# Vision tower on one core: the second group's first tiles and the first quad's start in a new order

## The chip, the cores and the metric

The kernel runs on one core of a Trainium2 chip, in fp32. The metric is the device time of one execution in microseconds (us). TensorE multiplies matrices into PSUM banks, VectorE (DVE), ScalarE (ACT) and GpSimd (POOL) work on elements, SyncE (SP) issues DMAs, and ScalarE issues some too.

## What is computed

64 images of 224 x 224 x 3 are cut into 14 x 14 patches of 16 x 16 x 3 pixels, so 196 tokens an image, and each patch is embedded in 192 channels. Two residual blocks follow, the first a mixing of tokens by circulant softmax weights, the second a soft mixture of 8 experts with 4 slots each:

```python
h = tok(x, W, b)                                  # (64, 196, 192)
h = h + attn(layernorm(h), W_A, W_V, W_proj, b_proj)
h = h + ffn(layernorm(h), slot_params, scale, W_down, b_down, W_up, b_up)
# attn: z = x @ W_A per head (12), z_star = softmax over the tokens,
#       out_i = sum_j z_star[(j - i) mod N] / N * V_j, then W_proj
# ffn:  Xn, slots L2-normalised; dispatch softmax over tokens, combine softmax over 32 slots
#       (named D and C), gelu between W_down and W_up
```

## The kernel before

**Tiles.** A group is 128 rows of patches (an image has 14 such rows), and there are 7 groups. A row has 14 patches across, so a group is 14 tiles (GRID = 14), one for each patch column, 98 tiles in all. Of a tile n, `turn(n)` on VectorE transposes 128 x 768 pixels from x_raw into x_t (L673), `embed(n)` on TensorE multiplies them with w_tok (12 matmuls in the trace, L951), and `rows(n)` on VectorE adds the bias and puts the result into h_rows (L686). x_raw has two buffers, one for the left half of the columns and one for the right (half 0, 1 for group 0, half 2, 3 for group 1); a load of one half is 16 DMAs of 168 KB by SP (L379), and the transpose of its first tile waits until all 16 have landed. x_t has three buffers, so `turn(n)` waits for `embed(n - 3)`. The first group's tiles use two PSUM banks in turn (HB and V); from tile 14 on all use HB, so `embed(n)` waits for `rows(n - 1)`.

**Constants.** ScalarE issues, behind its share of the first pixels, three DMAs that count on s_const: pack (all small constants and transform tables), w_v (96 partitions) and w_p (97 partitions, L652). VectorE then squares the slot parameters (`square_slots`, L846 and L848), splits w_v, w_p and the inverse transform into high and low parts (`split_weights`, L840 and L843), and scales the slots (`scale_slots`, L853 to L860), for which POOL takes a power (L485).

**Quads.** Behind the embedding the work goes by quads of 4 images, 16 in all. When group 0 is done, SP and ScalarE copy its rows with DMAs into h, laid out by image (`move_h`, L364). For a quad, VectorE takes statistics (`norm_stats`, L694) and moments (`norm_moments`, L701 to L715), POOL a power -1/2 (`rstd`, L425), VectorE the shift (`norm_shift`, L720), ScalarE the normed images (L500), and POOL the sums and differences of the halves of the tokens (L433, L434). TensorE makes the forward transform of each image (`forward`), ScalarE copies it out (`spectra`), and TensorE makes the head products of the four (`heads`), transposes them (`turn_heads`, L1000) and brings them back to tokens (`head_tokens`). VectorE takes the maximum (`head_max`, L725), ScalarE the exponential, VectorE the norm (`head_norm`, L729 and L731), and TensorE transposes that (`turn_soft`, L1013).

**What sets the order.** Every engine has its own list, written out by hand: a prologue, then `step(s)` for s from -1 on. A step holds the later parts of quads s and s - 1, the start of quad s + 1 as described above, and up to 7 tiles. Engines meet by semaphores alone, and each works through its list in order, so a wait holds what is behind it. In the prologue TensorE embeds tiles 0 to 16, and VectorE, when group 0 is done, waits for s_const, does the three constant parts and then tiles 14 to 16. Step -1 holds tiles 17 to 23 and the start of quad 0. SP's list has the load of half 2 (after 7 transposes), four moves of quad 0, the load of half 3, more moves, and the load of half 4, which waits for 21 transposes; ScalarE issues eight moves (four of quad 0, four of quad 1).

Of the kernel before, what the change touches and what calls it, by code (L numbers as in the profile page):

```python
# [17 lines left out]
GRID = SIDE // PATCH  # L18
# [10 lines left out]
QI = 4  # L29
QUADS = IMAGES // QI  # L30
# [13 lines left out]
LEAD = 3  # L44
# [126 lines left out]
def build(nc, x, tok_b, pack, w_v_in, w_p_in, w_tok_in, out):  # L171
    ctx = ExitStack()
    with ctx:
# [487 lines left out]
        def _(dve):  # L661
            def turn(n):

                j = n % GRID
                s, w = j // HT, j % HT
                if n < GRID:
                    for chunk, (half, a0, a1) in enumerate(CHUNKS):
                        if (half, a0) == (s, w):
                            dve.wait_ge(s_x_first[chunk], 16 * 16)
                elif w == 0:  # L670
                    dve.wait_ge(s_x[s], 256 * (n // GRID))
                after(dve, s_tok, n - XT + 1)
                nc.vector.transpose(x_t[n % XT][:, :, :, :].rearrange("p c u t -> p u c t"),  # L673
                                    x_raw[s][:, :, :, w * PIX:(w + 1) * PIX]).then_inc(s_turn, 1)

            def rows(n):
                g, j = n // GRID, n % GRID
                dve.wait_ge(s_tok, n + 1)
                if j == 0 and g > 2:
                    for quad in range(QUADS):  # L680
                        if LAST[quad] == g - 2:
                            dve.wait_ge(s_h[quad % 3], moved(quad))
                    dve.wait_ge(s_he[g % 2], moved_early(g - 2))
                src = (HB, V)[n % 2] if n < GRID else HB
                dst = first_rows if g == 0 else h_rows[g % 2]
                nc.vector.tensor_tensor(dst[:, j, :], src[:, 0:DIM], b_tok[:, :], ALU.add).then_inc(s_rows, 1)  # L686
# [150 lines left out]
            def split_weights():  # L837
                whole = ((w_v, w_v_parts), (w_p, w_p_parts), (inv, inv_parts))
                for w, (hi, _) in whole:
                    nc.vector.tensor_copy(hi[...], w).then_inc(s_parts, 1)  # L840
                dve.wait_ge(s_parts, 3)
                for w, (hi, lo) in whole:
                    nc.vector.tensor_tensor(lo[...], w, hi[...].bitcast(F32), ALU.subtract).then_inc(s_parts, 1)  # L843

            def square_slots():
                nc.vector.tensor_tensor(slots_sq[:, :, :], slots, slots, ALU.mult).then_inc(s_ready, 1)  # L846
                dve.wait_ge(s_ready, 1)
                nc.vector.tensor_reduce(slot_norm[:, 0], slots_sq[:, :, :].rearrange("p s (n m) -> p s m n", m=NP),  # L848
                                        AX.X, ALU.add).then_inc(s_ready, 1)

            def scale_slots():
                dve.wait_ge(s_ready, 3)
                nc.vector.tensor_scalar(slot_norm[:, 2], slot_norm[:, 1], L2_EPS, None, ALU.add).then_inc(s_ready, 1)  # L853
                dve.wait_ge(s_ready, 4)
                nc.vector.reciprocal(slot_norm[:, 3], slot_norm[:, 2]).then_inc(s_ready, 1)
                dve.wait_ge(s_ready, 5)
                nc.vector.tensor_scalar(slot_norm[:, 0], slot_norm[:, 3], scale_c, None, ALU.mult).then_inc(s_ready, 1)
                dve.wait_ge(s_ready, 6)
                for s in range(2):
                    last = nc.vector.tensor_tensor(slots_n[:, s, :].rearrange("p (n m) -> p n m", m=NP),  # L860
                                                   slots[:, s, :].rearrange("p (n m) -> p n m", m=NP),
                                                   slot_norm[:, 0, s, :].unsqueeze(1).to_broadcast([CH, NE, NP]),
                                                   ALU.mult)
                last.then_inc(s_ready, 1)

            def step(s):
# [59 lines left out]
                on(head_norm, s + 1)  # L926
                tile(rows, 6)

            turn(0)
            turn(1)  # L930
            dve.wait_ge(s_embed, N_FIRST)
            for n in range(GRID):
                if n + 2 < GRID:
                    turn(n + 2)
                rows(n)
            dve.wait_ge(s_const, N_CONST)
            square_slots()
            split_weights()
            scale_slots()
            turn(GRID)  # L940
            for n in range(GRID, GRID + LEAD):
                if n + 1 < GRID + LEAD:
                    turn(n + 1)
                rows(n)
            for s in range(-1, QUADS + 2):
                step(s)

        @block.tensor
        def _(pe):
# [9 lines left out]
            def embed(n):  # L959
                first = n < GRID  # L960
                after(pe, s_rows, n - 1 if first else n)
                pe.wait_ge(s_turn, n + 1)
                dst = (HB, V)[n % 2] if first else HB
                for k in range(KQ):
                    last = mm(dst[:, 0:DIM], x_t[n % XT][:, k, :, :], w_tok[:, k, :],
                              start=(k == 0), stop=(k == KQ - 1))
                last.then_inc(s_tok, 1)
# [7 lines left out]
            def forward(k, i):  # L975
                b = k * QI + i
                pe.wait_ge(s_sd, b + 1)
                if i >= 2:
                    pe.wait_ge(s_spec, b - 1)
                elif i == 0:  # L980
                    after(pe, s_coef, k)
                dst = A[i % 2][0:CH, 0:2 * TOK].rearrange("p (s c k) -> p s c k", s=2, c=2)
                for s in range(2):
                    for e in range(2):
                        last = mm(dst[:, s, :, e * QTR:(e + 1) * QTR], sumdif[i][:, e, s * CH:(s + 1) * CH],
                                  fwd[:, e, :])
                last.then_inc(s_A, 1)

            def heads(k):
                pe.wait_ge(s_spec, k * QI + QI)  # L990
                for i in range(QI):
                    for s in range(2):
                        last = mm(A[0][32 * i:32 * i + 32, 0:TOK], w_a[:, s, :], spec[i][:, s, :],
                                  start=(s == 0), stop=(s == 1))
                last.then_inc(s_zp, 1)

            def turn_heads(k):
                pe.wait_ge(s_zh, k + 1)
                for c in range(2):
                    last = nc.tensor.transpose(A[1][0:HALF, c * 128:(c + 1) * 128], zh[:, c * HALF:(c + 1) * HALF],  # L1000
                                               ident)
                last.then_inc(s_zp, 1)
# [158 lines left out]
            def step(s):  # L1161
# [52 lines left out]
                on(head_tokens, s + 1)  # L1214
                tile(6)

            pe.wait_ge(s_embed, N_FIRST)
            for n in range(GRID + LEAD):
                embed(n)
            pe.wait_ge(s_const, N_CONST)  # L1220
            for s in range(-1, QUADS + 2):
                step(s)


# [35 lines left out]
```

## Time and profile before

| | |
|---|---|
| median of 3 timed runs | 706.57 us (703.64 to 708.98) |
| profiled execution | 703.2 us |
| its span, first to last instruction | 701.4 us |
| TensorE matmul, share of the span busy | 91% |
| VectorE, ScalarE, POOL, share busy | 72%, 53%, 42% |
| granted TensorE clock, mean | 0.974 of full |

The profile is of one execution. Times in it count from the span's start. A chain of waits leads back from the last instruction to what released each step. Busy shares are means over stages with different limits, so a change in one stage is to be read from that stage. PE is TensorE's matmul queue, PEld its weight loads, SPq and ACTq the issuing of DMAs by SP and ScalarE; q1 and q10 are the DMA queues of SP and ScalarE.

### The profile page before, as it was taken

To read this page: it belongs to the slowest core of one execution; us is meant where nothing else is said; L and a number is where in the kernel's file an instruction comes from. 1 tells how busy PE (TensorE), PEld (TensorE's weight loads), DVE (VectorE), ACT (ScalarE), POOL (GpSimd) and SP (SyncE) were. 2 spreads that over 40 slices of the span, in tenths; PEclk is the share of its full clock that TensorE was granted. 3 is DMA by queue.
4 is the path that set the end of the run, shared out by engine and by line. 5 is a ranking of instruction groups with operands and counts; after the bars stand their busy time and mean duration, and the time that the engine had idled before them with its cause. 6 is when DMAs were issued, how large, how long until landed. Compare 5 with 4: busy or idle time off the path is not lost.

```text
span 701.4 us, 16978 instructions
## 1 busy us (share of the span) xinstructions
PE 640.4 (91%) x6440; PEld 594.0 (85%) x6440; DVE 507.1 (72%) x1393; ACT 368.5 (53%) x880; POOL 291.6 (42%) x297
## 2 busy tenths in 40 slices
PE   3947999999999999999999999999998898989874
PEld 3946899999999998989999999999997888888752
DVE  2645397869788877978887969788876858585732
ACT  0000443656556565757565656556566757575442
POOL 0010372735454462737361734454463727272210
PEclk9979999999999999999999999999999999999975
DMA  9967727261827254027155361820202020000011
GB/s 242 277 156 160 159 61 155 62 120 41 174 66 159 66 126 97 13 66 163 37 107 120 84 125 38 180 68 2 61 11 68 4 62 10 22 17 16 20 35 35
DMA packets 64044, 61.12 MB, mean 87 GB/s; under 512 B 5531, under 2 KB 63708, under 8 KB 63836
## 3 DMA queue, kind: packets, MB, share of 16 engines
q1 hardware_dynamic: 57874, 54.47, 34.9%
q10 hardware_dynamic: 6090, 5.57, 3.0%
q8 instruction: 52, 0.85, 0.5%
q14 instruction: 28, 0.23, 0.1%
HBM read 40.75 MB, written 9.63 MB: 72 GB/s over the span
## 4 chain that ended last, share of the span: by engine, by line
PE 64%; issue 13%; POOL 7%; DVE 5%; DMA 4%; ACT 4%; ACTq 2%; DVEq 0%; POOLq 0%
PE bank L951 59%; DMA xn<-in_w_p 4%; POOL spec_lo L442 2%; ACTq L355 2%; POOL sm L454 2%; PE bank L1080 2%; POOL sm L425 1%; DVE c_n L815 1%; POOL u_spec L449 1%; DVE u_spec_lo L749 1%; ACT xln L500 1%; DVE sm L720 1%; PE bank L1120 1%; ACT xn L556 1%; PE bank L1126 0%
## 5 line engine op out<-in xcount | busy, mean ns | idle before, releaser
L951 PE MATMUL bank<-w_tok,x_t 128*128 128x192 f32 x1320 | 240.3, 334 | 25.7 <-DVE x_t L673 23.9
L951 PEld LDWEIGHTS bank<-w_tok,x_t 128*128 128x128 f32 x1320 | 218.3, 194 | 34.4 <-issue 17.6
L449 POOL TENSOR_TENSOR u_spec<-v_own,v_cross 98x384 f32<-98x384 f32 x64 | 64.3, 1005 | 115.6 <-DVE v_cross L742 115.6
L454 POOL TENSOR_TENSOR sm<-sm,halves 98x16 f32<-98x16 f32 x16 | 46.6, 2911 | 135.2 <-DVE sm L781 135.2
L673 DVE STREAM_TRANSPOSE x_t<-x_raw 128x768 f32<-128x768 f32 x98 | 93.0, 961 | 10.8 <-DMA x_raw<-in_x 10.8
L442 POOL TENSOR_TENSOR spec_lo<-spec,spec_hi 96x392 fp32r<-96x392 f32 x64 | 74.3, 1161 | 18.5 <-ACT spec_hi L511 18.5
L951 PE MATMUL bank<-w_p_hi,mix_t_hi 96*98 96x192 f32 (+1 forms) x256 | 66.8, 261 | 6.1 <-DVE mix_t_lo L755 6.1
L686 DVE TENSOR_TENSOR h_rows<-bank,b_tok 128x192 f32<-128x192 f32 x98 | 34.2, 349 | 49.6 <-PE bank L951 49.6
L951 PE MATMUL bank<-w_v_hi,spec_hi 96*98 96x192 f32 x256 | 69.2, 270 | 0.0
L951 PE MATMUL bank<-inv_hi,u_spec_hi 98*96 98x196 f32 x256 | 68.4, 267 | 0.1
L556 ACT ACTIVATE xn<-h_rows,sm 98x192 f32<-98x192 f32 x128 | 61.1, 541 | 8.8 <-DVE sm L791 8.8
L951 PE MATMUL bank<-w_p_hi,mix_t_lo 96*98 96x192 f32 x256 | 65.0, 254 | 0.0
L951 PE MATMUL bank<-inv_hi,u_spec_lo 98*96 98x196 f32 x256 | 64.8, 253 | 0.0
L951 PE MATMUL bank<-inv_lo,u_spec_hi 98*96 98x196 f32 x256 | 64.8, 253 | 0.0
L951 PE MATMUL bank<-w_v_hi,spec_lo 96*98 96x192 f32 x256 | 64.6, 253 | 0.0
L951 PE MATMUL bank<-w_v_lo,spec_hi 96*98 96x192 f32 x256 | 64.5, 252 | 0.0
L951 PE MATMUL bank<-w_p_lo,mix_t_hi 96*98 96x192 f32 (+1 forms) x256 | 64.4, 252 | 0.0
L500 ACT ACTIVATE xln<-h,sm 98x192 f32<-98x192 f32 x128 | 59.5, 537 | 5.1 <-DVE sm L720 5.1
L765 DVE TENSOR_TENSOR h_rows<-bank,h 98x384 f32<-98x384 f32 x64 | 34.9, 545 | 30.3 <-PE bank L951 30.2
L951 PE MATMUL bank<-pack,sumdif 98*96 98x98 f32 x512 | 55.7, 251 | 0.7 <-POOL sumdif L434 0.6
L433 POOL TENSOR_TENSOR sumdif<-xln 98x192 f32<-98x192 f32 x64 | 40.6, 634 | 29.5 <-ACT xln L500 29.5
L951 PEld LDWEIGHTS bank<-pack,sumdif 98*96 98x96 f32 x512 | 49.4, 163 | 3.4 <-POOL sumdif L434 2.1
(121 smaller groups left out, 1440.4 us busy)
## 6 DMA issues: line engine op xcount, KB each, us to landing
x_raw<-in_x SPq DMA_DIRECT2D x192, 168.0 KB, 5.4
out<-h_rows SPq DMA_DIRECT2D x32, 294.0 KB
h<-h_rows SPq DMA_DIRECT2D x114, 73.5 KB
x_raw<-in_x SPq DMA_DIRECT2D x16, 96.0 KB, 7.2
x_raw<-in_x ACTq DMA_DIRECT2D x16, 96.0 KB, 7.6
pack<-in_pack ACTq DMA_DIRECT2D x1, 1198.0 KB
x_raw<-in_x SPq DMA_DIRECT2D x16, 72.0 KB, 6.1
x_raw<-in_x ACTq DMA_DIRECT2D x16, 72.0 KB, 6.5
```

Of the source, the lines that this page charges most:

```text
L355: engine.dma_start(x_raw[s][BLK * a:BLK * a + BLK, u, :, a0 * PIX:a1 * PIX], part[a, :, :, a0 * PIX:a1 * PIX]).then_inc(s_x_first[chunk], 16)
L433: nc.gpsimd.tensor_tensor(sumdif[i][:, 0, :], a[:, 0, :], a[:, 1, :], ALU.add)
L442: nc.gpsimd.tensor_tensor(lo[:, :, :], spec[i][:, :, :], hi[:, :, :].bitcast(F32), ALU.subtract).then_inc(s_spec_lo, 1)
L449: nc.gpsimd.tensor_tensor(u_spec[i % 2][:, :, :], v_own[i % 2][:, :, :], v_cross[i % 2][:, :, :], ALU.add).then_inc(s_u, 1)
L454: nc.gpsimd.tensor_tensor(sm2[:, 5:7, :, :], sm2[:, 2:4, :, :], halves[0:HALF, :, :, :], ALU.pow).then_inc(s_root, 1)
L500: last = nc.scalar.activation(xln[i][:, c, :], h[k % 3][:, c, i, :], ACT.Identity, bias=sm[:, 4, c, i:i + 1], scale=sm[:, 1, c, i:i + 1])
L556: last = nc.scalar.activation(xn[:, i, c, :], h1[:, c, q * QI + i, :], ACT.Identity, bias=sm2[:, 4, c, i:i + 1], scale=sm2[:, 1, c, i:i + 1])
L673: nc.vector.transpose(x_t[n % XT][:, :, :, :].rearrange("p c u t -> p u c t"), x_raw[s][:, :, :, w * PIX:(w + 1) * PIX]).then_inc(s_turn, 1)
L686: nc.vector.tensor_tensor(dst[:, j, :], src[:, 0:DIM], b_tok[:, :], ALU.add).then_inc(s_rows, 1)
L765: nc.vector.tensor_tensor(h1[:, :, q * QI + i, :], J[0:HALF, 0:2 * DIM].rearrange("p (c d) -> p c d", c=2), h[k % 3][:, :, i, :], ALU.add) ...
L951: return nc.tensor.matmul(dst, lhsT, rhs, start=start, stop=stop, **kw)
L1080: last = nc.tensor.transpose(F[i % 2][0:CH, at:at + HALF], xn[:, i, c, s * CH:(s + 1) * CH], ident[0:HALF, 0:HALF])
```

## The change

On VectorE and TensorE the end of the prologue and step -1 are replaced by a function `first_step` with an order of its own, for tiles 14 to 23 and the start of quad 0; the loop then begins with step 0. The lists of ScalarE, POOL and SP are the same. On VectorE the transposes of tiles 14 to 17 stand ahead of the wait for the constants, the weights are split behind tile 18, and the quad's start is spread between tiles. On TensorE the transforms come after 5 tiles instead of 7, with tiles between them.

```diff
@@ VectorE
+            def first_step():
+
+                n = GRID
+                turn(n)
+                turn(n + 1)
+                rows(n)
+                turn(n + 2)
+                rows(n + 1)
+                turn(n + 3)
+                dve.wait_ge(s_const, N_CONST)
+                square_slots()
+                for i in range(QI):
+                    norm_stats(0, i)
+                rows(n + 2)
+                norm_moments(0)
+                turn(n + 4)
+                rows(n + 3)
+                norm_shift(0)
+                turn(n + 5)
+                rows(n + 4)
+                scale_slots()
+                split_weights()
+                turn(n + 6)
+                rows(n + 5)
+                rows(n + 6)
+                turn(n + 7)
+                head_max(0)
+                rows(n + 7)
+                turn(n + 8)
+                head_norm(0)
+                rows(n + 8)
+                turn(n + 9)
+                rows(n + 9)
...
-            dve.wait_ge(s_const, N_CONST)
-            square_slots()
-            split_weights()
-            scale_slots()
-            turn(GRID)
-            for n in range(GRID, GRID + LEAD):
-                if n + 1 < GRID + LEAD:
-                    turn(n + 1)
-                rows(n)
-            for s in range(-1, QUADS + 2):
+            first_step()
+            for s in range(QUADS + 2):
                 step(s)
@@ TensorE
+            def first_step():
+                for n in range(GRID, GRID + 5):
+                    embed(n)
+                pe.wait_ge(s_const, N_CONST)
+                forward(0, 0)
+                forward(0, 1)
+                embed(GRID + 5)
+                forward(0, 2)
+                forward(0, 3)
+                embed(GRID + 6)
+                heads(0)
+                turn_heads(0)
+                embed(GRID + 7)
+                head_tokens(0)
+                embed(GRID + 8)
+                embed(GRID + 9)
+
             pe.wait_ge(s_embed, N_FIRST)
-            for n in range(GRID + LEAD):
+            for n in range(GRID):
                 embed(n)
-            pe.wait_ge(s_const, N_CONST)
-            for s in range(-1, QUADS + 2):
+            first_step()
+            for s in range(QUADS + 2):
                 step(s)
```

VectorE's list behind the last bias sums of group 0, in the kernel before. L846 and L848 are the squares, L840 and L843 the splits, L853 to L860 the scaling, L673 a tile's transpose.

```order
L686 TENSOR_TENSOR h_rows<-bank,b_tok 128x192 x3
L846 TENSOR_TENSOR slots_sq<-pack 96x64
L848 TENSOR_REDUCE slot_norm<-slots_sq 96x8
L840 CAST w_v_hi<-xn 96x384
L840 CAST w_p_hi<-xn 97x384
L840 CAST inv_hi<-pack 98x392
L843 TENSOR_TENSOR w_v_lo<-xn,w_v_hi 96x384
L843 TENSOR_TENSOR w_p_lo<-xn,w_p_hi 97x384
L843 TENSOR_TENSOR inv_lo<-pack,inv_hi 98x392
```

The same place in the changed kernel, where L694 is the statistics of quad 0.

```order
L686 TENSOR_TENSOR h_rows<-bank,b_tok 128x192 x3
L673 STREAM_TRANSPOSE x_t<-x_raw 128x4x6x32 x2
L686 TENSOR_TENSOR h_rows<-bank,b_tok 128x192
L673 STREAM_TRANSPOSE x_t<-x_raw 128x4x6x32
L686 TENSOR_TENSOR h_rows<-bank,b_tok 128x192
L673 STREAM_TRANSPOSE x_t<-x_raw 128x4x6x32
L846 TENSOR_TENSOR slots_sq<-pack 96x64
L848 TENSOR_REDUCE slot_norm<-slots_sq 96x8
L694 BN_STATS st<-h 98x6 x8
L686 TENSOR_TENSOR h_rows<-bank,b_tok 128x192
```

Four transposes and two bias sums now stand ahead of the squares, and the statistics ahead of the third bias sum.

VectorE's list around the softmax of the heads (L725, L729, L731) as it changes, the last four tiles of the stretch.

```order
+L673 STREAM_TRANSPOSE x_t<-x_raw 128x4x6x32
+L725 TENSOR_REDUCE z_m<-bank 128x1
+L686 TENSOR_TENSOR h_rows<-bank,b_tok 128x192
+L673 STREAM_TRANSPOSE x_t<-x_raw 128x4x6x32
+L729 RECIPROCAL z_m<-z_m 128x1
+L731 TENSOR_SCALAR z_n<-z_e,z_m 128x196
+L686 TENSOR_TENSOR h_rows<-bank,b_tok 128x192
+L673 STREAM_TRANSPOSE x_t<-x_raw 128x4x6x32
 L686 TENSOR_TENSOR h_rows<-bank,b_tok 128x192
```

The maximum stands now ahead of the bias sum of tile 21 and the transpose of tile 22, and the transpose of tile 23 behind the bias sum of tile 22; before, both transposes stood ahead of the maximum.

TensorE's list from its start, first of the kernel before: sumdif is the input of the forward transforms, spec that of the head products, zh and zh_t those of their transpose and of the token product, z_n that of the last transpose of the stretch.

```order
L951 MATMUL bank<-w_tok,x_t 128x192 x126
L951 MATMUL bank<-pack,sumdif 96x2x49 x16
L951 MATMUL bank<-w_tok,x_t 128x192 x6
L951 MATMUL bank<-spec,pack 32x196 x8
L951 MATMUL bank<-w_tok,x_t 128x192 x6
L1000 MATMUL bank<-pack,zh 98x128 x2
L951 MATMUL bank<-pack,zh_t 128x196 x2
L951 MATMUL bank<-w_tok,x_t 128x192 x6
L1013 MATMUL bank<-pack,z_n 98x128 x2
```

The same of the changed kernel.

```order
L977 MATMUL bank<-w_tok,x_t 128x192 x114
L977 MATMUL bank<-pack,sumdif 96x2x49 x8
L977 MATMUL bank<-w_tok,x_t 128x192 x6
L977 MATMUL bank<-pack,sumdif 96x2x49 x8
L977 MATMUL bank<-w_tok,x_t 128x192 x6
L977 MATMUL bank<-spec,pack 32x196 x8
L1026 MATMUL bank<-pack,zh 98x128 x2
L977 MATMUL bank<-w_tok,x_t 128x192 x6
L977 MATMUL bank<-pack,zh_t 128x196 x2
L977 MATMUL bank<-w_tok,x_t 128x192 x12
L1039 MATMUL bank<-pack,z_n 98x128 x2
```

Six rows of this list are one tile. The transforms start after 19 tiles instead of 21, two tiles stand between them and the head products, and nothing stands now between the head products and their transpose.

## Rows read from the trace of the kernel before

**Rows 1.** The page's first line.

```profile
span 701.4 us, 16978 instructions
```

**Rows 2.** The chain of waits from 0 to 130 us: start, us, what.

```profile
18.46 27.18 DMA xn<-in_w_p
...
50.46 3.73 PE bank L951 x12
```

**Rows 3.** Busy time by stretch, with the granted clock (PEclk).

```profile
core 0: us, PE busy (x) PEld busy (x) DVE busy (x) ACT busy (x) POOL busy (x), PEclk, DMA share, GB/s
40.00:45.00 5.00, 1.28 (x8) 0.98 (x7) 0.36 (x1) 0.00 (x0) 0.00 (x0) 0.83 0.32 69
50.40:85.10 34.70, 28.51 (x174) 25.18 (x175) 14.72 (x37) 9.41 (x21) 8.04 (x11) 0.95 0.80 175
```

**Rows 4.** DMAs: issues to landing, the issuing queues, x_raw's last load, packets 42 to 43 us.

```profile
x_raw<-in_x SPq DMA_DIRECT2D x192, 168.0 KB, 5.4
...
23.08 11.14 SPq L379 DMA_DIRECT2D x_raw<-in_x  x16
41.70 4.26 SPq L364 DMA_DIRECT2D h<-h_rows  x4
...
41.70 10.12 ACTq L364 DMA_DIRECT2D h<-h_rows  x8
...
L379 SPq DMA_DIRECT2D x_raw<-in_x x1: 1560/1560/1560, 32.7 to 32.7; - x1
...
DMA to landing us min/median/max: 15.2/15.2/15.2
...
q10 hardware_dynamic: 9, 0.01, 3.7%
q1 hardware_dynamic: 9, 0.01, 3.1%
```

**Rows 5.** Order of time, 46 to 67 us: start, us, engine, line, what [idle before <-releaser].

```profile
46.09 0.34 DVE L840 CAST w_v_hi<-xn 96x384 fp32r<-96x384 f32 x1
...
47.96 0.56 DVE L843 TENSOR_TENSOR inv_lo<-pack,inv_hi 98x392 fp32r<-98x392 f32 x1
...
49.34 1.83 DVE L673 STREAM_TRANSPOSE x_t<-x_raw 128x768 f32<-128x768 f32 x2
...
50.46 3.72 PE L951 MATMUL bank<-w_tok,x_t 128*128 128x192 f32 x12 [9.18 <-DVE x_t L673]
...
54.63 2.22 PE L951 MATMUL bank<-w_tok,x_t 128*128 128x192 f32 x12 [0.45 <-DVE h_rows L686]
...
57.30 2.22 PE L951 MATMUL bank<-w_tok,x_t 128*128 128x192 f32 x12 [0.45 <-DVE h_rows L686]
...
60.94 2.19 PE L951 MATMUL bank<-w_tok,x_t 128*128 128x192 f32 x12 [1.43 <-DVE x_t L673]
...
63.44 2.17 DVE L694 BATCH_NORM_STATS2 st<-h 98x6 f32<-98x192 f32 x8
...
66.81 0.17 DVE L715 SCALAR_TENSOR_TENSOR sm<-sm 98x8 f32<-98x8 f32 x1
```

**Rows 6.** Order of time, 67 to 86 us.

```profile
67.06 1.65 POOL L425 TENSOR_TENSOR sm<-sm,neg_halves 98x8 f32<-98x8 f32 x1 [18.85 <-DVE sm L715]
...
72.54 0.92 PE L951 MATMUL bank<-pack,sumdif 98*96 98x98 f32 x8
...
73.64 0.92 PE L951 MATMUL bank<-pack,sumdif 98*96 98x98 f32 x8 [0.18 <-POOL sumdif L434]
...
76.60 2.14 PE L951 MATMUL bank<-w_tok,x_t 128*128 128x192 f32 x12
...
78.67 0.89 PE L951 MATMUL bank<-spec,pack 96*32 96x196 f32 x16
...
83.35 0.36 DVE L725 TENSOR_REDUCE z_m<-bank 128x1 f32<-128x196 f32 x1 [1.25 <-PE bank L951]
...
85.11 0.38 PE L1013 MATMUL bank<-pack,z_n 128*98 128x128 f32 x2
```

## The prediction

> **What bounds the kernel now.** The whole run takes 701.4 us by the profile [rows 1]. I read the chain of waits first, then the table of stretches, then the two DMA queues, then the order of time from 41 to 86 us; the change touches nothing outside that stretch, and behind it TensorE sets the pace. Numbers here are us from the span's start.
>
> The chain shows the hole that the change aims at. A DMA issued at 18.46 (w_p, the last of the three that s_const counts) ends 27.18 later, at 45.64, and TensorE starts its next work at 50.46 [rows 2]. The table of stretches has TensorE busy for 1.28 of the 5.00 us from 40 to 45, with the granted clock at 0.83 in the mean, and for 28.51 of the 34.70 us from 50.4 to 85.1 with the clock at 0.95 [rows 3]. So there are two pools of lost time: the hole of 9.2 us before tile 14 (41.3 to 50.46), and 6.2 us of waits among the ten tiles and the first quad's start. tile 14 takes 3.72 us at the low level (1.2 GHz), tile 15 takes 2.22 at the high one (2.4 GHz), so the hole costs 1.5 us beside itself [rows 5].
>
> **What else is late in the hole.** Tile 14 needs x_raw half 2, and the old order hides when that came in, since the transpose of tile 14 stands behind the weight splits. The usual load of x_raw lands 5.4 us after its issue; by that, the last of the sixteen, issued at 32.7, would be there at 38.1. But for this very load the trace gives 15.2 us: 32.7 + 15.2 = 47.9 [rows 4]. That is later than w_p's 45.64. From 42 to 43 us each of the two queues moves 9 packets for 3.7% and 3.1% of the sixteen engines: under one engine's share of 6.25% [rows 4]. The load of w_p and the rest of x_raw drip through what must be one DMA engine, while the others are empty. The change touches neither queue, so I take 47.9 for the moment at which the new order can begin.
>
> The Trainium skill (DMA: Bandwidth & Descriptors, "Why a DMA increments its semaphore by 16 and not by 1") says that a transfer is cut over the largest number of engines up to 16 that divides its slowest dimension, which leaves w_p with its 97 partitions on one engine; the same page ("Queues, rings and completion order") has each engine take turns between queues. This speaks against the change: without it the start would be 41.6, with it the queue behind that engine is late whatever VectorE does. The trace agrees with it (3.7% and 3.1%).
>
> **The change part by part.** It adds and removes no arithmetic. Counted by milestones of TensorE, with durations of the old trace:
>
> 1. The start. The squares, splits and scales go from ahead of tile 14's transpose. They ran from 45.66 to 49.34; the splits alone are 46.09 to 48.5 [rows 5]. Now the transpose starts at 47.9, and TensorE 1.1 us later as before (49.34 to 50.46), at 49.0. Gain 1.5. The hole is still 7.7 us, so the clock is down again, and tile 14 takes 3.72 as before.
> 2. Tiles 15 and 16 follow as before by 4.17 and 2.67 us (50.46, 54.63, 57.30): 53.2 and 55.8, the latter done at 58.0. In VectorE's queue the squares (0.5) and the eight statistics (2.17 [rows 5]) stand now behind the transpose of tile 17 and ahead of tile 16's bias sum. Transpose 17 ends at 56.6, so they last until 59.1, and bias sum 16, wanted at 58.0, comes 1.1 late. Tile 17, which has one bank with 16, starts at 59.5; it was 60.94. There it had stood behind a transpose put after the bias sum, 1.4 us, so the two orders lose about the same. Gain so far 1.4. Tile 18 at 62.1, done at 64.3.
> 3. The norm chain. Its last VectorE step (L715) started at 66.81 and the first forward transform at 72.54, 5.7 us later, through POOL's power (1.65), the shift, ScalarE's table load and first norm, and POOL's sums [rows 5, 6]. In the new order L715 comes at 60.0, so the transform can start at 65.7. That is 6.8 earlier, but two tiles fewer are done by then (14 to 18, not 14 to 20), worth 2 x 2.66 = 5.3 us at the old rate. TensorE waits 1.4 us for it (64.3 to 65.7). Gain 6.8 - 5.3 = 1.5.
> 4. Tiles between transforms. Transforms come 1.1 apart (72.54, 73.64) where the sums set them and take 0.8 of the queue: 65.7, 66.8. Tile 19 at 67.6, transforms 2 and 3 at 69.6 and 70.3, tile 20 at 71.1, the head products at 73.1, with 2.0 for a tile as from 76.60 to 78.67 [rows 6]. The splits (2.4) and scales (0.9) run on VectorE from 64.6 to 68.0 beside this; transpose 20 ends at 68.8, before it is wanted. They cost nothing here. Old time of the head products: 78.67, with eight tiles done (14 to 21). New: 73.1, with seven (14 to 20). Less one tile of 2.0, the gain has become 5.6 - 2.0 = 3.6. This is the good part: no bank is handed over bare here.
> 5. The softmax. The turn of the heads no longer has a tile between it and ScalarE's copy: heads 0.9, copy 0.3 and handovers put it at 74.4, some 0.5 of waiting. Tile 21 at 74.7, the token product at 76.7, done at 77.6. Then VectorE has the maximum (0.36 [rows 6]) ahead of bias sum 21 and of transpose 22: 77.7, 78.0, 78.2 to 79.2, so tile 22 starts at 79.4 though TensorE was free at 77.5: a wait of 1.9. Bias sum 22 at 81.6 stands ahead of transpose 23 (81.9 to 82.9): tile 23 at 83.0, a wait of 1.65. Before, tiles 22 and 23 had their transposes ready and waited 0.5 together. These give back 0.5 + 1.9 + 1.65 - 0.5 = 3.6.
> 6. Step 0 begins with the transpose of z_n on TensorE: 83.0 + 2.0 = 85.0, against 85.11 [rows 6].
>
> Sum: 3.6 - 3.6 = 0.0, with 0.1 either way from rounding. From step 0 on both kernels issue the same, and nothing that step 0 needs is later: the splits end at 68.0 and are wanted at 85, and the loads of group 2 wait for 21 transposes, 70.0 before and 68.8 now, so they start about 1 us earlier.
>
> **Costs that the old trace does not show.** The first is how the x_raw landing moves: below 47.9 the change gains one for one (tile 14 could start as early as 42.7), above it loses one for one. The second is when the first quad's h has landed. Its pieces are issued from 41.7 on: four by SP until 46.0, and ScalarE's eight, of which four are of this quad, over 10.12 us, so until 46.8 [rows 4]. With the 5.4 us of a usual load they are there by about 52, with 15.2 at 62. Statistics want them at 57.0 now and wanted them at 63.44 before, without a wait [rows 5]. So the cost lies between 0 and 6.4; I take 0, being nearest to the usual load and to an engine that w_p has left at 45.64.
>
> **The profiled run** took 703.2 us around its span of 701.4, and the three timed ones 703.64 to 708.98 with a median of 706.57. The zero is put on that median, with the tenth of rounding up: 706.7. About 1% (7 us) is what a measurement of this kernel can tell from no change.
>
> **Rivals.**
> A. The first x_raw is in early, as its usual 5.4 us would have it, and the change does what it says. TensorE would start at 42.7 instead of 49.0, 6.3 earlier, and the clock might stay up, 1.5 more: 7.8 at most. But h at about 52 then stops the statistics, which would want it at 49, some 3 us; left are 4 to 5, so 702. For it: all but a few packets of the load had moved by 41. Against it: the landing at 47.9, and a semaphore counts only whole transfers. Chance 0.13.
> B. The statistics wait for h. They stand ahead of bias sum 16 now, and with them TensorE's next tile and everything behind. The price is one for one from 57.0 on: h at 60 makes 709.7, and 6.4 at most makes 713.1. For it: four h pieces share the engines with the load of half 3. Against it: they are short and w_p is gone. Chance 0.12.
> C. VectorE's queue between the tiles is worse or better than counted (2 us of waits from the order of maximum, bias sum and transpose, steps 2 and 5): 704.7 or 708.7, both no change by measurement. Chance 0.15, split evenly.
> The forecast, no difference within 1.5 us, has the remaining 0.60.
>
> **How the numbers follow.** A alone reaches below -7 us only if h is early too: 0.04, with an odd gain elsewhere 0.06 faster by over 1%. B beyond 7 us, or x_raw later still, 0.05 slower. The rest, 0.89, is within 1%. The range takes A's 702 at the low end and B's 709.7 at the high end, with the runs' own scatter of 2 to 3 us about the median inside: 702 to 710.
>
> **What would show it.** In the new profile: VectorE idle from 41.7 until about 47.9, released by x_raw and no longer by w_p; TensorE's next work at 49.0; the first forward transform near 65.7; a wait of TensorE on the transposes of tiles 22 and 23 of 1.5 to 2 us each; and the z_n transpose at 85.0. Transpose 14 near 41.7 would make A right. An idle VectorE ahead of the first statistics, released by h, would make B right.

## The result and the profile after

The changed kernel takes 710.7 us in the median of 22 runs (707.35 to 713.61), the kernel before 706.8 us in 22 runs beside them (702.85 to 710.46): a ratio of 1.0058, with a 95% interval of 1.0038 to 1.0079. It is slower by 4 us where no difference was forecast. Of its profile the page shows this, first the span, then the granted clock in 40 slices, then the transposes of the tiles with their count, busy time, mean and the wait ahead of them:

```profile
span 710.0 us, 16979 instructions
...
PEclk9978899999999999999999999999999999999965
...
L673 DVE STREAM_TRANSPOSE x_t<-x_raw 128x768 f32<-128x768 f32 x98 | 93.3, 962 | 18.0 <-DMA x_raw<-in_x 18.0
```

The clock row has a slice of 7 for the hole (36 to 53 us) and two of 8 behind it, up to 89 us, where the kernel before had 0.95 in the mean from 50.4 to 85.1 [rows 3]. VectorE waits 18.0 us for x_raw in all, 11.1 of them ahead of its first tile; in the kernel before it is 10.8 in all. In order of time (start, us, engine, line, what, and in brackets the wait and who ended it), against [rows 5, 6]:

```profile
49.43 1.84 DVE L673 STREAM_TRANSPOSE x_t<-x_raw 128x768 f32<-128x768 f32 x2 [6.46 <-DMA x_raw<-in_x]
...
50.55 4.18 PE L977 MATMUL bank<-w_tok,x_t 128*128 128x192 f32 x12 [7.98 <-DVE x_t L673]
...
55.18 2.33 PE L977 MATMUL bank<-w_tok,x_t 128*128 128x192 f32 x12 [0.45 <-DVE h_rows L686]
...
59.11 2.16 DVE L694 BATCH_NORM_STATS2 st<-h 98x6 f32<-98x192 f32 x8
...
62.16 0.17 DVE L715 SCALAR_TENSOR_TENSOR sm<-sm 98x8 f32<-98x8 f32 x1
...
67.99 0.89 PE L977 MATMUL bank<-pack,sumdif 98*96 98x98 f32 x8 [1.52 <-POOL sumdif L434]
68.35 1.18 POOL L434 TENSOR_TENSOR sumdif<-xln 98x192 f32<-98x192 f32 x1
...
69.58 1.62 PE L977 MATMUL bank<-pack,sumdif 98*96 98x98 f32 x8 [0.70 <-POOL sumdif L434]
...
70.54 0.94 DVE L843 TENSOR_TENSOR w_p_lo<-xn,w_p_hi 97x384 fp32r<-97x384 f32 x1
...
71.00 4.09 PE L977 MATMUL bank<-w_tok,x_t 128*128 128x192 f32 x12
71.03 0.91 POOL L433 TENSOR_TENSOR sumdif<-xln 98x192 f32<-98x192 f32 x1
...
84.92 2.19 PE L977 MATMUL bank<-w_tok,x_t 128*128 128x192 f32 x12 [1.70 <-DVE x_t L673]
...
88.54 2.19 PE L977 MATMUL bank<-w_tok,x_t 128*128 128x192 f32 x12 [1.43 <-DVE x_t L673]
...
90.56 0.38 PE L1039 MATMUL bank<-pack,z_n 128*98 128x128 f32 x2
```

Tile 14's transpose waits for x_raw and not for w_p, as the prediction says. Group 0's last bias sum ended at 42.97 here and at 41.67 in the kernel before, so to compare I take 1.3 off every number: the transpose starts at 48.1 (forecast 47.9), tile 14 at 49.2 (49.0), L715 at 60.9 (60.0), the first transform at 66.7 (65.7). Tiles 22 and 23 wait 1.7 and 1.4 us for their transposes. But around the second transform something stands that no step had: transform 1 takes 1.62 us where transform 0 takes 0.89, and tile 19 takes 4.09. POOL's sum ahead of transform 1 (1.18) and VectorE's split (0.94, where a split took 0.56 before [rows 5]) are long too. The table of stretches gives the clock:

```profile
core 0: us, PE busy (x) PEld busy (x) DVE busy (x) ACT busy (x) POOL busy (x), PEclk, DMA share, GB/s
...
66.00:67.00 1.00, 0.47 (x3) 0.17 (x2) 0.49 (x2) 1.00 (x4) 0.29 (x1) 1.00 0.51 137
67.00:68.00 1.00, 0.01 (x1) 0.04 (x1) 0.90 (x4) 1.00 (x4) 1.00 (x3) 1.00 0.46 128
68.00:69.00 1.00, 0.88 (x8) 0.72 (x8) 1.00 (x4) 1.00 (x3) 1.00 (x2) 1.00 0.42 116
...
71.00:72.00 1.00, 1.00 (x5) 1.00 (x4) 1.00 (x2) 0.76 (x2) 1.00 (x3) 0.50 0.01 3
...
76.00:77.00 1.00, 1.00 (x13) 1.00 (x12) 0.00 (x0) 0.73 (x2) 0.00 (x0) 1.00 0.99 238
```

PEclk is 1.00 (2.4 GHz) until 69 and 0.50 (1.2 GHz) from there until 76. What TensorE did ahead of the fall is in the same rows: 0.47 us of work from 66 to 67 and 0.01 from 67 to 68, waiting for POOL's sums. Between the two transforms comes a second wait, of 0.70 us.

All stages can be read off one stretch, from the end of group 0's last bias sum to the z_n transpose with which step 0 begins. The rows below are from the profiles of both kernels and of the experiments (us; "14 to z_n" is from tile 14's transpose on, L1039 and its like):

| kernel | group 0 to 14 | 14 to z_n | sum | clock falls near 69 |
|---|---|---|---|---|
| before, three profiles | 7.67, 8.73, 7.80 | 35.8, 36.5, 36.0 | 43.4, 45.3, 43.8 | no |
| changed, first profile | 6.46 | 41.1 | 47.6 | yes |
| changed, three more | 6.90, 6.88, 7.01 | 37.9, 37.7, 37.8 | 44.8, 44.6, 44.8 | no |

The third profile of before and the fourth of the changed kernel are those of b_w12 and a_w12 below, whose edit lies behind this stretch. Group 0 itself ends at another time in each execution, 41.2 to 43.0 us in these profiles.

### The profile page after: what moved, and what is told of

The parts are those of the page before. It is cut to its first block, busy times and chain, and to the rows that moved or that the text cites. A ratio compares the mean times of both kernels' runs of the same rounds, so it can differ in the third digit from the quotient of the medians.

```text
span 710.0 us, 16979 instructions
## 1 busy us (share of the span) xinstructions
PE 647.0 (91%) x6440; PEld 600.9 (85%) x6440; DVE 508.9 (72%) x1393; ACT 368.2 (52%) x880; POOL 292.9 (41%) x297
## 4 chain that ended last, share of the span: by engine, by line
PE 74%; DVE 9%; issue 6%; ACT 3%; DMA 3%; POOL 3%; SPq 1%; ACTq 1%; DVEq 0%; POOLq 0%
PE bank L977 69%; DMA x_raw<-in_x 3%; PE bank L1106 2%; SPq L379 1%; DVE st L694 1%; DVE u_spec_lo L749 1%; POOL spec_lo L442 1%; POOL sm L454 1%; DVE x_t L673 1%; DVE c_n L815 1%; ACT xln L500 1%; DVE sm L720 1%; DVE mix_t_lo L755 1%; DVE v_cross L742 1%; PE bank L1146 1%
## 5 line engine op out<-in xcount | busy, mean ns | idle before, releaser
L977 PE MATMUL bank<-w_tok,x_t 128*128 128x192 f32 x1320 | 245.0, 339 | 26.1 <-DVE x_t L673 23.4
L977 PEld LDWEIGHTS bank<-w_tok,x_t 128*128 128x128 f32 x1320 | 222.7, 197 | 34.7 <-issue 14.7
L673 DVE STREAM_TRANSPOSE x_t<-x_raw 128x768 f32<-128x768 f32 x98 | 93.3, 962 | 18.0 <-DMA x_raw<-in_x 18.0
```

The lines of the kernel that those rows point to most:

```text
L977: return nc.tensor.matmul(dst, lhsT, rhs, start=start, stop=stop, **kw)
```

## The experiments

I set two theories against each other. CLOCK: waits around the transforms let the clock fall. PORT: VectorE's splits and POOL's sums hold each other up.

**a_warm: TensorE kept busy.** `warm(n)` issues n matmuls of w_tok with w_tok into a bank that is not in use yet (each of them is two in the trace).

```diff
+                warm(4)
                 forward(0, 0)
+                warm(2)
                 forward(0, 1)
```

> Changed kernel plus six matmuls on weights alone (into a bank not in use yet): four ahead of the first forward transform, two ahead of the second. Measured by the stretch from the end of group 0's last bias sum to the transpose of z_n, which is 43.4 us before (41.67 to 85.11) and 47.6 us in the changed kernel (42.97 to 90.56). Theory CLOCK (the waits of TensorE around the first two transforms let the granted clock fall for 6.8 us, and that is most of the loss): the clock stays high from 55 us on, tile 19 takes 2.2 instead of 4.1 us, the stretch shrinks by about 3 us to 44.6, the whole time by 2 to 3.5 us against the changed kernel. Theory PORT (VectorE's splits and POOL's sums slow each other when they run together, and that is most of the loss): the splits and sums keep their long times (0.9 us each), the stretch shrinks by under 1 us.

707.75 us in 12 runs, 1.0021 of before (0.9993 to 1.005). The clock stayed up, tile 19 took 2.14 us, and from tile 14 on it took 38.2 us, though the splits kept their 0.8 to 0.9 us. The stretch as a whole was 46.5 and not the 44.6 expected, because group 0 ended early in this execution (40.85) and x_raw came as late as ever (49.12), 8.3 us behind it. The run speaks for CLOCK, with 3 us by the medians.

**a_late: splits behind the sums.**

```diff
-                scale_slots()
-                split_weights()
                 turn(n + 6)
                 rows(n + 5)
+                scale_slots()
+                split_weights()
                 rows(n + 6)
```

> Changed kernel with scaling and splits moved from behind tile 18's bias sum to behind tile 19's, where POOL's sums are over. PORT: splits take 0.55 us and sums 0.59 again, transforms 1 to 3 come as soon as in the prediction, 1.1 us apart, and the stretch (47.6 us in the changed kernel) shrinks by 2 us or more, with the clock kept high because the wait between transforms 0 and 1 has gone. CLOCK: the wait of 1.5 us ahead of transform 0 stays, the clock falls as before at about 69 us, tile 19 still takes 4 us, and the stretch shrinks by under 1 us though splits and sums are fast again.

709.7 us in 12 runs, 1.0042 (1.0014 to 1.007). In its profile the order of time shows POOL's sum, tile 19, and the split,

```profile
68.42 0.59 POOL L434 TENSOR_TENSOR sumdif<-xln 98x192 f32<-98x192 f32 x1
...
68.91 3.63 PE L977 MATMUL bank<-w_tok,x_t 128*128 128x192 f32 x12
...
75.15 0.55 DVE L843 TENSOR_TENSOR w_p_lo<-xn,w_p_hi 97x384 fp32r<-97x384 f32 x1
```

and the table of stretches the clock:

```profile
67.00:68.00 1.00, 0.89 (x9) 0.72 (x9) 0.00 (x0) 1.00 (x3) 1.00 (x3) 1.00 0.62 168
68.00:69.00 1.00, 1.00 (x9) 1.00 (x10) 0.00 (x0) 0.97 (x3) 1.00 (x3) 0.76 1.06 250
69.00:71.00 2.00, 2.00 (x8) 2.00 (x8) 0.00 (x0) 0.86 (x2) 2.00 (x4) 0.50 1.11 198
71.00:72.00 1.00, 1.00 (x5) 1.00 (x4) 0.00 (x0) 0.00 (x0) 1.00 (x2) 0.54 1.08 227
```

Sum and split are short again, transforms 0 and 1 are 1.0 apart and not 1.6, and the clock falls all the same (3.63 for the tile). So the fall needs no slowed sum and no second wait: in this execution it came behind a wait of 1.5 us ahead of transform 0. It lasted 3.4 us here and 6.8 in the changed kernel. Neither theory had the size right: the stretch is 45.3, 2.3 less than in the changed kernel, which is PORT's number, but 0.9 of this is an earlier x_raw, and from tile 14 on it is 1.4 (39.7 against 41.1). PORT's slowing is real, and for the splits the Trainium skill (SBUF — State Buffer, "Who interferes with whom") has a rule: a VectorE instruction with two inputs in SBUF contends with a GpSimd instruction that reads SBUF. The trace agrees (0.94 against 0.55 for the split, 0.91 against 0.59 for the sum). How little it costs this path is shown by a_warm_late below.

**a_tail: the tail's waits.**

```diff
                 turn(n + 7)
-                head_max(0)
-                rows(n + 7)
                 turn(n + 8)
-                head_norm(0)
-                rows(n + 8)
+                rows(n + 7)
                 turn(n + 9)
+                head_max(0)
+                head_norm(0)
+                rows(n + 8)
                 rows(n + 9)
```

> Changed kernel with the transposes of tiles 22 and 23 ahead of the maximum and the norm on VectorE. By the count of step 5 in the prediction the waits of TensorE for these transposes (1.7 and 1.4 us in the trace) go, and the stretch shrinks by about 3 us (47.6 to 44.6), the whole time by 2.5 to 3.5 us. Rival: the wait only changes its name (the z_n transpose waits for VectorE's norm, as it is no longer ahead of two tiles) and the gain is under 1 us. The low clock at 69 us stays in both.

706.8 us, 0.9994 (0.9968 to 1.0021), 3.9 under the changed kernel. Tile 23 and the z_n transpose:

```profile
82.57 2.22 PE L977 MATMUL bank<-w_tok,x_t 128*128 128x192 f32 x12 [0.45 <-DVE h_rows L686]
84.63 0.38 PE L1039 MATMUL bank<-pack,z_n 128*98 128x128 f32 x2
```

From the fourth transform to z_n it took 11.7 us, against 14.5 in the changed kernel. So step 5's 3 us were counted rightly and could be had back. I had expected the low clock at 69 to stay. It did not come here, in the same order as in the first profile of the changed kernel up to there: this was the first sign that the fall is a chance.

**b_pad: w_p's load in the kernel before.**

```diff
-    w_p = np.zeros((CH + 1, 2, DIM), np.float32)
+    w_p = np.zeros((CH + 2, 2, DIM), np.float32)
...
-            act.dma_start(w_p, w_p_in).then_inc(s_const, 16)
+            act.dma_start(xn[0:CH + 2, 1, :, :], w_p_in).then_inc(s_const, 16)
```

> Kernel before, with w_p stored and loaded with 98 partitions (one row of zeros more) instead of 97. Theory ONE-ENGINE (97 partitions go through one DMA engine, and x_raw's half 2 is held behind it on that engine): s_const is complete before group 0 ends at 41.3, VectorE starts the squares at 41.7 instead of 45.7 with no wait, and tile 14's transpose starts at about 45.4 instead of 49.3 without waiting for x_raw: 3.5 to 4 us faster, more if the clock stays up. Rival (the DMA engines are just full and the last load in the queue is late whatever its shape): w_p lands a little earlier or not at all, under 1 us gained.

699.4 us in 6 runs, 0.9895 (0.9856 to 0.9934).

```profile
42.30 0.21 DVE L846 TENSOR_TENSOR slots_sq<-pack 96x64 f32<-96x64 f32 x1
...
45.98 1.82 DVE L673 STREAM_TRANSPOSE x_t<-x_raw 128x768 f32<-128x768 f32 x2
```

The squares start at 42.30 with no wait (the last bias sum ended at 42.39, and the two overlap), tile 14's transpose 3.6 us behind group 0 and not 7.7. ONE-ENGINE holds as against its rival: one row more, and both loads are in early. Which engines carried them no view of the trace shows. One partition more takes 4 us off by the trace; the 6.7 us of the medians are discussed under b_pad_w12.

**after_r2: the changed kernel again.**

> The changed kernel once more, unchanged, for a second profile. CLOCK: if the waits before transforms 0 and 1 are the cause, the granted clock falls again near 69 us and tile 19 takes 3.5 to 4.1 us; the stretch from the end of group 0 to the z_n transpose is 47 to 48 us (first profile 47.6). If the fall was a chance of that one execution, tile 19 takes 2.2 us and the stretch is 44 to 45 us.

One execution of 709.2 us. No fall: transforms 0 and 1, tile 19, and z_n.

```profile
67.65 0.89 PE L977 MATMUL bank<-pack,sumdif 98*96 98x98 f32 x8 [1.52 <-POOL sumdif L434]
...
69.24 0.92 PE L977 MATMUL bank<-pack,sumdif 98*96 98x98 f32 x8 [0.70 <-POOL sumdif L434]
...
70.00 2.14 PE L977 MATMUL bank<-w_tok,x_t 128*128 128x192 f32 x12
...
87.16 0.38 PE L1039 MATMUL bank<-pack,z_n 128*98 128x128 f32 x2
```

From transform 0 to z_n it took 19.5 us, against 22.6 in the first profile: the fall cost 3.1 us. Yet the run is only 2.6 us under the first. It starts step 0 at 87.16 and not at 90.56, 3.4 us earlier, loses 3.2 us in step 12, which took 37.2 in the first profile, and wins 2.4 behind the last z_n transpose. The z_n transposes of steps 12 and 13 are 35.51 us apart in the kernel before,

```profile
535.85 0.43 PE L1013 MATMUL bank<-pack,z_n 128*98 128x128 f32 x2 [1.56 <-DVE z_n L731]
...
571.36 0.38 PE L1013 MATMUL bank<-pack,z_n 128*98 128x128 f32 x2
```

and 40.40 here:

```profile
537.90 0.43 PE L1039 MATMUL bank<-pack,z_n 128*98 128x128 f32 x2 [1.56 <-DVE z_n L731]
...
578.30 0.38 PE L1039 MATMUL bank<-pack,z_n 128*98 128x128 f32 x2
```

All other steps agree within 0.05 us between these two profiles, but for the last. In step 12 the clock was low for 7 us:

```profile
538.00:539.00 1.00, 1.00 (x12) 1.00 (x13) 0.80 (x3) 0.63 (x2) 0.00 (x0) 1.00 0.34 79
539.00:546.00 7.00, 7.00 (x35) 6.88 (x33) 1.49 (x3) 2.76 (x8) 1.96 (x2) 0.51 0.37 91
546.00:548.00 2.00, 1.81 (x21) 1.61 (x19) 0.83 (x2) 1.86 (x5) 0.00 (x0) 1.00 0.39 123
```

There are no more tiles from step 12 on, and TensorE waits 1.56 us for z_n at its start.

**a_warm_late, a_old, a_warm_late_tail: combinations.** The first has the edits of a_warm and a_late, the third those and a_tail's. a_old puts `dve.wait_ge(s_const, N_CONST)`, squares, splits and scales back ahead of `turn(n)`.

> Changed kernel with both edits: the six extra matmuls ahead of transforms 0 and 1, and scales and splits behind tile 19's bias sum. CLOCK and PORT together: from tile 14's transpose to the z_n transpose it takes 37 to 37.5 us, as the prediction had counted (37.1), against 41.1 in the changed kernel and 38.2 with the extra matmuls alone; the whole time is 3 to 3.5 us under the changed kernel and within 1 us of the kernel before. If the loss has another part that neither names, it stays at 38 us or more.

> Changed kernel with the wait for the constants, the squares, splits and scales put back ahead of tile 14's transpose (the old place), everything behind in the new order. x_raw is late anyway, so this should cost only 49.3 - 47.9 = 1.5 us at the start, and the splits no longer run beside POOL's sums. PORT and CLOCK: from tile 14's transpose to z_n 37 to 38 us if the clock stays up, 40 if it falls; from the end of group 0 to z_n 44.7 to 47.7. Rival (the new place of the constants is worth its price): slower than the changed kernel by 1 us or more.

> The two edits of the run before and the transposes of tiles 22 and 23 ahead of the maximum. The three parts should add up: 37.2 - 2.9 = 34.3 us from tile 14's transpose to z_n, about 41 us from the end of group 0 (before: 43.4), and the whole time 2 to 3 us under the kernel before (0.996 to 0.997). If the gain of the tail edit came from the clock and not from the waits, only 1 us comes on top here.

a_warm_late: 708.1 us, 1.0033 (1.0007 to 1.0059), 38.4 us from tile 14 on where 37 to 37.5 were expected: a miss. Moving the splits gained nothing over a_warm alone; behind the fourth transform it took 15.1 us where a_warm took 14.5, so the splits cost there what they had cost beside the sums. a_old: 709.2 us, 1.0036 (1.0008 to 1.0064), which is not apart from the changed kernel. The rival, that the new place of the constants is worth 1 us or more, is not borne out. No profile of it is used, so it decides nothing between the theories. a_warm_late_tail: 705.0 us, 0.9984 (0.9955 to 1.0013) where 0.996 to 0.997 was expected, 35.1 from tile 14 on. The tail adds 3.3 us in the trace; the sum with the late splits falls short by 0.8.

**before_r2 and after_r3: more profiles.**

> The kernel before once more, unchanged, for a second profile. If the granted clock's falls beside a wait of TensorE are a chance that both kernels share, this one can show a fall in step 12 (35.51 us without, 37.2 to 40.4 with one in five of the profiles so far); between 54 and 85 us there is none, and the stretch from the end of group 0 to the z_n transpose is 43.4 us again.

> The changed kernel for a third profile. CHANCE (the fall near 69 us comes in some executions and not in others): the stretch is either 44.8 (as in the second profile) or 47 to 48 us (as in the first). From a mean of these and the 43.4 of before the changed kernel loses 1.4 to 4.2 us in this stretch.

The kernel before took 710.5 us in this execution: step 12 took 38.8 us, with a fall, step 14 took 37.1 and not 35.5, and w_p was 1 us later, 5.05 behind group 0. The stretch was 45.3, where I had expected 43.4 again. So the falls in step 12 are its own as well, and 13 of its 22 runs lie at 706 and more. The changed kernel took 707.1, no fall near 69, step 12 38.8.

**b_w12 and a_w12: step 12 kept busy in both.** `fill(n)` is as `warm(n)`, into the bank HB, once the last tile's bias sum is done.

```diff
+                if s == 12:
+                    fill(5)
                 on(turn_soft, s)
...
                 tile(4)
+                if s == 11:
+                    fill(3)
                 on(project, s, 3)
```

> Kernel before plus eight matmuls on weights alone in the two waits of TensorE at the end of step 11 and the start of step 12. CHANCE: the falls of the clock in step 12 stop, the slow half of the executions (706.4 to 710.5) goes, and the median drops from 706.8 to about 703.5, all runs within 701 to 705. If the scatter of 7 us comes from elsewhere, it stays and the median moves by under 1 us.

> Changed kernel with the same eight matmuls. Against the run before, step 12 is the same in both, so what is left is the start alone: without the fall near 69 us 1.4 us above (705), with it 4.2 us above (707.7). If the change lost its time by making step 12's falls more frequent, the two kernels would now be within 1.5 us in all runs; if in the start, the median of this one stays 2 to 4 us above.

b_w12: 703.8 us, 0.9962 (0.9937 to 0.9987), eleven of twelve runs within 703.0 to 705.2, one at 707.7, while the kernel before scattered from 702.8 to 710.4 on the same chip. Step 12 takes 35.51. So most of the scatter of this kernel is the clock's fall in step 12. a_w12: 706.9 us, 1.0005 (0.998 to 1.003), 3.1 above b_w12. Its runs lie from 703.8 to 708.7, eight of twelve above 706.6.

**a_warm_w12: both places kept busy in the changed kernel.**

> Changed kernel with the six extra matmuls around transforms 0 and 1 and the eight in steps 11 and 12. Both chances of the clock's fall are gone, so what is left against the kernel before with the eight matmuls (703.83 us) is the plain order: tile 14's transpose 1.0 to 1.2 earlier, 1.5 to 2.1 us more behind it. CLOCK: median 704.5 to 705.3, that is 1.6 to 2.4 us under the changed kernel with the eight matmuls alone (706.89), and the upper two thirds of that kernel's runs (706.6 to 708.7) are gone. If the fall near 69 us were rare, the median would stay within 0.5 us of 706.9.

704.9 us, 0.9991 (0.9968 to 1.0014): 2.0 under a_w12, eleven of twelve runs within 703.9 to 705.9. The upper group is gone. With both chances out, the changed order stands 1.05 us above b_w12 by the medians. The two were timed on different chips, where the kernel before had 706.3 and 706.95; by the ratios to it (0.9991 and 0.9962) the changed order stands 2.0 us above.

**a_pad, b_pad_w12, a_tail_pad_w12: with w_p's load mended.**

> Changed kernel with w_p loaded over 98 partitions. ONE-ENGINE: x_raw's half 2 is in when group 0 ends or within 2 us of it, so tile 14's transpose starts 4.5 to 6.5 us earlier than in the changed kernel (6.5 to 7.0 us behind group 0's end), now ahead of the kernel before with the same edit (3.6). The statistics then want h at about 9 us behind group 0's end plus the x_raw wait; if h lands at about 11 to 13 us, VectorE waits 2 to 3 us for it ahead of bias sum 16, and this is rival B of the prediction. Whole time 4 to 6 us under the changed kernel, at or above the kernel before with the edit (699.4). Rival: x_raw is held by something else and the transpose still starts 5 us or more behind group 0's end, gain under 2 us.

> Kernel before with w_p over 98 partitions and the eight matmuls in steps 11 and 12. The load edit alone gave 0.9895 with no fall of the clock in step 12 in its profile and its runs within 698.8 and 701.5. If these runs had step 12 free of falls by luck, the matmuls change nothing now (699.2 to 700.2, against 703.83 with the matmuls alone: 3.6 to 4.2 us for the load). If the load edit had done more than shift the start, it goes below 699.

> Changed kernel with three edits: w_p over 98 partitions, transposes 22 and 23 ahead of the maximum, the eight matmuls. If the new order is the better one once its input is there and its tail is mended, this beats the kernel before with the load edit and the matmuls by 1 to 4 us (695.5 to 698.5). If the statistics wait for h, or the clock falls near the transforms in most runs, it is 699 us or more.

a_pad: 704.2 us, 0.9969 (0.9944 to 0.9994), 6.5 under the changed kernel. Last bias sum of group 0, tile 14's transpose, statistics:

```profile
42.42 0.36 DVE L686 TENSOR_TENSOR h_rows<-bank,b_tok 128x192 f32<-128x192 f32 x1 [1.59 <-PE bank L977]
43.39 1.84 DVE L673 STREAM_TRANSPOSE x_t<-x_raw 128x768 f32<-128x768 f32 x2 [0.62 <-DMA x_raw<-in_x]
...
52.46 2.18 DVE L694 BATCH_NORM_STATS2 st<-h 98x6 f32<-98x192 f32 x8
```

x_raw is in 0.6 us behind group 0, not 6.5 to 7. The statistics start 9.7 us behind group 0 and do not wait: h is there by then, so rival B had no room, and my guess of 11 to 13 was wrong. With w_p mended in both, the changed order is still the slower one, 4.8 us above b_pad, though its stretch is 38.1 us against 39.8. In the profiles the difference is 1.9 us, and step 12 explains it: 38.8 us, with a fall, against 35.5. The other 3 us of the medians no profile shows. b_pad_w12: 699.7 us, 0.9907 (0.9871 to 0.9943). The matmuls change nothing beside b_pad (699.4), whose six runs, by their narrow spread and the one profile, had step 12 free of falls; the one profile of b_pad_w12 has a fall in step 13 instead (37.0 us against 35.5). Against b_w12 the load is worth 4.1 us, the trace's size. a_tail_pad_w12: 696.1 us in 6 runs, 0.9867 (0.9831 to 0.9902), the fastest of all.

```profile
43.71 1.84 DVE L673 STREAM_TRANSPOSE x_t<-x_raw 128x768 f32<-128x768 f32 x2 [1.41 <-DMA x_raw<-in_x]
...
78.39 0.38 PE L1044 MATMUL bank<-pack,z_n 128*98 128x128 f32 x2
```

From group 0's end (42.30) to z_n it takes 36.1 us, against 39.5 in b_pad_w12. So the new order is the better one once its input is there and its tail is mended.

## Why the prediction was wrong

The sum for the plain order nearly held. Where the clock did not fall, the stretch took 44.6 to 44.8 us in three profiles, against 43.4, 45.3 and 43.8 of the kernel before: 0.5 more by the means, where 0.0 was forecast. In the timed runs with both chances out it is 1.05 by the medians and 2.0 by the ratios. What failed is that the sum had no term for a fall of the clock behind the waits among the tiles. The prediction also took 7 us for the least that can be told from no change; over 22 runs of each kernel the interval was 1.5 us either way.

- **Step 1 held.** Tile 14's transpose came 6.5 to 7.0 us behind group 0, forecast 6.2; the gain over the kernel before was 1.25 us by the means, forecast 1.5. The cause was named rightly, too: with w_p over 98 partitions x_raw is in 0.6 and 1.4 us behind group 0. That is as the Trainium skill's rule has it (DMA: Bandwidth & Descriptors, "Why a DMA increments its semaphore by 16 and not by 1"), by which 97 leaves one engine.
- **Step 2 held** but for the clock, which rose 0.5 us later in the first profile (tile 14 took 4.18, tile 15 2.33).
- **Step 3 is the one that failed.** It has "TensorE waits 1.4 us for it (64.3 to 65.7)", as a wait that costs its own length. The wait was 1.5, and in the first profile the clock fell behind it for 6.8 us: transform 1, tile 19 and transforms 2 and 3 ran at the low level, 3.1 us more than in the second profile. Keeping TensorE busy there took 3.0 us off the median of the changed kernel (a_warm) and 2.0 off that of a_w12. The kernel before has a wait of 1.7 us ahead of tile 20 (70.21) and no fall there in any of its profiles; why it is spared was not tried.
- **Step 4** has the splits "cost nothing here". The sum ahead of transform 1 took 1.18 us and not 0.59, beside VectorE's casts (68.47 to 69.74), later sums 0.91 beside the splits' subtractions, and transform 1 came 1.6 behind transform 0, not 1.1: 0.5 us. The rest of the step held where the clock did not fall.
- **Step 5 held**: 14.5 us from the fourth transform to z_n, forecast 14.7, and a_tail took 2.8 of it away.
- **"From step 0 on both kernels issue the same"** is true, and every step from 0 to 11 is alike to 0.05 us. But step 12 takes 35.5 or 38.8 us in the kernel before and 37.2 to 40.4 in the changed one, by the clock. The forecast's scatter was mostly these falls, without my knowing it.

The 3.9 us then are, by the medians: 2.0 the fall near 69 (a_w12 less a_warm_w12), 1.05 the plain order (a_warm_w12 less b_w12), and 0.9 that comes with step 12 (what the eight matmuls took from the changed kernel, 3.8, less what they took from the kernel before, 3.0). By the ratios to the kernel before on the same chip they are 1.0, 2.0 and 1.1 us. Each ratio has an interval of 1.5 to 1.8 us either way, so how the loss divides is not settled. That the fall costs 3.1 us when it comes is read from the traces.

The part of step 12 is likely to be real. All nine profiles with the changed start and without the eight matmuls, a_old's aside, have a step 12 of 37.2 to 40.4 us; of three with the old start (before, before_r2, b_pad) two have 35.5. The timed runs point the same way: in a_warm, where the fall near 69 is kept off, 11 of 12 runs lie at 706.3 or more, and with the eight matmuls added 11 of 12 lie under 706, while 9 of the 22 runs of the kernel before lie under 704.4 without any. Why the new start should bring more falls in step 12 stays open.

Of the rivals, A is refuted for this kernel. In a_pad its early x_raw is there, but not its wait for h, and 704.2 us is not its 702. B is refuted: no profile has a wait for h. C's sign was right: the order cost more than counted, by 0.5 us in the traces, 1.05 by the medians and 2.0 by the ratios, where C had 2. None of the rivals has a fall of the clock in it.

## What to carry to other kernels

A wait of TensorE is to be priced twice: its length, and what the matmuls behind it cost at the low clock if it falls. Move work into such a wait, or a few matmuls on constants, before counting on a new order. And ahead of any new order, look at which transfer ends the wait and over how many DMA engines it goes: one zero row on a load of 97 partitions was worth 4.1 us, as much as the whole change lost. It did not save the new order by itself: a_pad stayed above b_pad until the tail was mended and step 12 kept busy (a_tail_pad_w12).

## What was not expected of the hardware

- **The clock's fall is a chance of the execution.** The same order up to 69 us fell in one of five profiles and, by the timed runs of a_w12 (eight of twelve in the upper group), oftener than not. The Trainium skill (TensorE: Matmul & The Clock Gate, Part 1) says that the windows in which the chip looks at TensorE's activity run freely, so that the same kernel meets them at another place each time; the five profiles agree with it. So one profile with or without a fall says little, and the spread of the timed runs tells more than their median: eight matmuls brought 702.8 to 710.4 us down to 703.0 to 705.2 in eleven of twelve runs.
- **A short wait can do it.** From 66 to 68 us TensorE worked 0.48 of 2 us, with 1.52 of it one wait; the clock fell at 69 and was low for 6.8 us. In a_late, without the second wait, it was low for 3.4. In four profiles of the same order up to there, without a fall, the same wait of 1.52 us stands at the same place.
- **x_raw's last load** lands 5.6 to 8.3 us behind group 0 in ten profiles with the changed start and the old load. Most of this spread is group 0's own end (40.85 to 42.97): counted from the span's start tile 14's transpose begins between 47.75 and 49.50, 1.8 us apart.
